# A graph network on one core: node chunks of unequal size, and the second chunk's pieces dealt out from the pipeline's filling steps on

**Profiler page.** The page is one execution under the profiler, slowest core; times in us unless marked ns, Lnnn a source line. Parts: engine busy times, 40 slices in busy tenths (PEclk is TensorE's granted clock), DMA queues, the critical chain, the costliest instruction groups (busy, mean ns, idle before and its releaser), DMA issues. The chain is left out here.

```text
span 1280.5 us, 23332 instructions
## 1 busy us (share of the span) xinstructions
PE 1103.7 (86%) x6032; PEld 679.1 (53%) x6032; DVE 880.2 (69%) x2408; ACT 539.7 (42%) x1130; POOL 831.3 (65%) x656
## 2 busy tenths in 40 slices
PE   6979999999999997967998999799879988777626
PEld 4523343333433334856775777578657775444315
DVE  7658888888888883235577677866687787766415
ACT  2125555555545552112464365534553654332203
POOL 2067777777777770003668788888688888888830
PEclk9989999999999997977997899779988997655558
DMA  7479989999898982003657677777677777777682
GB/s 252 191 236 296 312 292 301 303 305 303 298 303 286 313 285 77 1 1 61 86 81 109 98 105 106 108 105 107 88 104 113 108 110 110 112 111 109 78 190 90
DMA packets 193927, 212.69 MB, mean 166 GB/s; under 512 B 40068, under 2 KB 166534, under 8 KB 193084
## 3 DMA queue, kind: packets, MB, share of 16 engines
q0 software_dynamic: 72576, 127.44, 47.5%
q1 hardware_dynamic: 118860, 82.14, 22.8%
q10 hardware_dynamic: 2416, 2.18, 0.5%
HBM read 157.47 MB, written 54.18 MB: 165 GB/s over the span
## 5 line engine op out<-in xcount | busy, mean ns | idle before, releaser
L466 POOL DMA_INDIRECT acc_d<-slots,idx x216 | 340.6, 1577 | 195.4 <-ACT slots L614 116.2
L431 POOL DMA_INDIRECT slots<-P_d,idx x324 | 312.6, 965 | 161.2 <-issue 89.9
L1304 PE MATMUL bank<-slots 128*128 128x256 f32 x648 | 232.5, 493 | 80.1 <-DVE slots L999 42.3
L527 ACT ACTIVATE slots<-slots 128x512 f32<-128x512 f32 x324 | 199.0, 630 | 204.6 <-DVE slots L842 200.9
L842 DVE TENSOR_TENSOR slots<-slots,quad 128x512 f32<-128x512 f32 x324 | 208.0, 682 | 58.1 <-DMA slots<-P_d,idx 53.5
L1304 PEld LDWEIGHTS bank<-slots 128*128 128x128 f32 x648 | 141.6, 237 | 132.5 <-DVE slots L999 75.3
L466 POOL DMA_INDIRECT acc_d<-edges,idx x108 | 170.8, 1581 | 41.9 <-issue 30.1
L1163 PE MATMUL quad<-w1e,ea 128*128 128x512 f32 x328 | 156.4, 621 | 10.9 <-DVE flag L810 5.3
L1163 PE MATMUL quad<-w1e,w 128*128 128x512 f32 x320 | 148.0, 605 | 2.1 <-DVE slots L842 2.1
L1240 PE MATMUL bank<-hT,big 128*128 128x256 f32 (+1 forms) x480 | 113.0, 378 | 1.8 <-DVE aggT L929 1.8
L990 DVE TENSOR_TENSOR slots<-quad,y 128x256 f32<-128x256 f32 x81 | 34.4, 424 | 116.2 <-PE quad L1294 111.0
(11 more groups left out here) (184 smaller groups left out, 1517.3 us busy)
## 6 DMA issues: line engine op xcount, KB each, us to landing
key_row<-keys_d SPq DMA_DIRECT2D x162, 128.0 KB
ea<-eaT_in SPq DMA_DIRECT2D x41, 256.0 KB, 6.1
w<-eaT_in SPq DMA_DIRECT2D x40, 256.0 KB
big<-gates_in SPq DMA_DIRECT2D x19, 328.0 KB
acc_d<-aggT SPq DMA_DIRECT2D x4, 1408.0 KB, 9.3
slots<-P_d,idx POOLq DMA_INDIRECT x324
w1h<-dst_d SPq DMA_DIRECT2D x324, 8.0 KB
w1h<-G_d SPq DMA_DIRECT2D x324, 16.0 KB
```

The costliest lines, as they stand in the source:

```text
L431: gp.indirect_dma_start(slots[:, CU * r + u, :], None, P_d[:, :], bass.IndirectOffsetOnAxis(ap=idx[:, r, u:u + 1], axis=0)).then_inc(gathe ...
L466: gp.indirect_dma_start(acc_d[j], bass.IndirectOffsetOnAxis(ap=idx[:, q, j:j + 1], axis=0), sums[q][:, j, :], None, compute_op=ALU.add).th ...
L527: s.activation(slots[:, CU * r + u, :], slots[:, CU * r + u, :], ACT.Relu).then_inc(c_relu, 1)
L1304: last = mm(banks[4][:, (j % 2) * MSG:(j % 2 + 1) * MSG], eq[q][:, j, :], msg[q][:, j, :], start=True, stop=True)
```

**Timings so far.**

| what | value |
|---|---|
| median of 3 runs | 1281.34 us (1280.58 to 1282.35) |
| the profiled execution | 1282.41 us, span 1280.5 us |
| TensorE busy | 1103.7 us (86%) |
| VectorE busy | 880.2 us (69%) |
| ScalarE busy | 539.7 us (42%) |
| GpSimd busy | 831.3 us (65%) |
| scatters with addition (line 466) | 324, 511.4 us busy |

**Reference program.**

```python
h = relu(layernorm(x))
m = relu(concat(h[src], edge_attr) @ W1.T + b1) @ W2.T + b2
agg = segment_sum(m, dst)
gi, gh = agg @ W_ih.T + b_ih, h @ W_hh.T + b_hh
r, z = sigmoid(i_r + h_r), sigmoid(i_z + h_z)
n = tanh(i_n + r * h_n)
x = x + h + batchnorm((1 - z) * n + z * h)        # x1: the input of layer 1
h = relu(layernorm(x))
hs, hv = h[:, :128] @ w_in2f_s, h[:, 128:] @ w_in2f_v  # the table G_d, 128 wide
edge = products(hs[dst], hv[dst], y, filter(f_ij))     # 256 sums per edge
agg = segment_sum(edge, src)                           # scattered into acc_d
x = x + output_products(agg)
```

**Patch.** Chunks of the node update get the bounds 0, 256, 482, 738, 994, 1250, so that chunk 1 has 226 nodes and the others 256. Phases then begin at the groups 0, 14, 29, 45 and 62. Chunk 1's pieces are dealt over ten steps from step -2 on (its two pieces of node sums both in step -2, r of block 0 in step -1, eleven pieces in steps 0 to 7); chunks 2, 3 and 4 get 9, 10 and 11 steps. The layer norm ahead of layer 0 and the output stage keep their chunks of 256.

```diff
+CS = [0, 256, 482, 738, 994, N]
+NCC = len(CS) - 1
...
-FIRST = [0] + [int((NC * c - W - 12) * NE / (N * GE)) + 1 for c in range(1, NCH)] + [NG]
+FIRST = [0] + [int((CS[c] - W - 12) * NE / (N * GE)) + 1 for c in range(1, NCC)] + [NG]
...
+        def part(l, c):
+            return slice(CS[c], CS[c + 1]) if l else chunk(c)
+
+        def width(l, c):
+            return CS[c + 1] - CS[c] if l else size(c)
+
+        def tile_rows(t):
+            c, half = t // 2, (width(1, t // 2) + 1) // 2
+            return (CS[c], half) if t % 2 == 0 else (CS[c] + half, width(1, c) - half)
...
         PLAN = {}
-        for c in range(1, NCH):
-            first, steps = FIRST[c - 1], FIRST[c] - FIRST[c - 1]
-            room = max(steps - 6, 1)
+        for c in range(1, NCC):
+            first, last = FIRST[c - 1] if c > 1 else -2, FIRST[c]
+            room = max(last - first - 6, 1)
             work = [("nodes", 0), ("nodes", 1)] + [(kind, j) for j in range(KC) for kind in ("r", "z", "n")]
             for k, item in enumerate(work):
                 PLAN.setdefault(first + k * room // len(work), []).append((c,) + item)
             for k, kind in enumerate(("mean", "var", "table")):
-                PLAN.setdefault(first + steps - 5 + k, []).append((c, kind, 0))
+                PLAN.setdefault(last - 5 + k, []).append((c, kind, 0))
...
-                    v.tensor_scalar(near_f[:, own], base_f[:, own], float(NC * (c + 1) - W if c + 1 < NCH else N), None, ALU.min)
+                    v.tensor_scalar(near_f[:, own], base_f[:, own], float(CS[c + 1] - W if c + 1 < NCC else N), None, ALU.min)
...
-                        last = mm(banks[6 + half][:, NC * (j % 2):NC * (j % 2) + size(c)], w2[:, k, j * P:(j + 1) * P], aggT[:, k, chunk(c)], start=(k == 0), stop=(k == KC - 1))
+                        last = mm(banks[6 + half][:, NC * (j % 2):NC * (j % 2) + width(1, c)], w2[:, k, j * P:(j + 1) * P], aggT[:, k, part(1, c)], start=(k == 0), stop=(k == KC - 1))
```

More of the change, by code:

```diff
@@ L32 @@
 TR = NT // 3
-FIRST = [0] + [int((NC * c - W - 12) * NE / (N * GE)) + 1 for c in range(1, NCH)] + [NG]
-assert GATES >= 2 * KC * 3 * HD and NG == CI * CU + 1 and NG % 2 == 1 and NT == 3 * TR
+FIRST = [0] + [int((CS[c] - W - 12) * NE / (N * GE)) + 1 for c in range(1, NCC)] + [NG]
+assert GATES >= 2 * KC * 3 * HD and max(b - a for a, b in zip(CS, CS[1:])) <= NC and NG == CI * CU + 1 and NG % 2 == 1 and NT == 3 * TR
 def need(engine, semaphore, value):
@@ L236, in phase @@
         def phase(g):
-            return sum(g >= f for f in FIRST[1:NCH])
+            return sum(g >= f for f in FIRST[1:NCC])
         PLAN = {}
-        for c in range(1, NCH):
-            first, steps = FIRST[c - 1], FIRST[c] - FIRST[c - 1]
-            room = max(steps - 6, 1)
+        for c in range(1, NCC):
+            first, last = FIRST[c - 1] if c > 1 else -2, FIRST[c]
+            room = max(last - first - 6, 1)
             work = [("nodes", 0), ("nodes", 1)] + [(kind, j) for j in range(KC) for kind in ("r", "z", "n")]
@@ L370, in step @@
                 window_in(g, q)
-            for c in range(NCH):
+            for c in range(NCC):
                 first, last = FIRST[c], FIRST[c + 1]
@@ L496, in square @@
                 need(act, ln[l]["var"], c - 1 + l)
-                s.activation(sq[l][c % 2][:, :, 0:size(c)], dev[l][c % 2][:, :, 0:size(c)], ACT.Square).then_inc(ln[l]["sq"], 1)
+                s.activation(sq[l][c % 2][:, :, 0:width(l, c)], dev[l][c % 2][:, :, 0:width(l, c)], ACT.Square).then_inc(ln[l]["sq"], 1)
             def root(l, c):
@@ L501, in root @@
                 need(act, ln[l]["norm"], c - 1 + l)
-                s.activation(std[l][c % 2][:, 0:size(c)], banks[var_bank[l][c % 2]][:, 0:size(c)], ACT.Sqrt, bias=epsb[:, :]).then_inc(ln[l]["std"], 1)
+                s.activation(std[l][c % 2][:, 0:width(l, c)], banks[var_bank[l][c % 2]][:, 0:width(l, c)], ACT.Sqrt, bias=epsb[:, :]).then_inc(ln[l]["std"], 1)
             act.dma_start(src_i.bitcast(i32), a["srck"]).then_inc(edges_loaded, 16)
@@ L571, in gates_out @@
                 need(act, d_x1, n)
-                s.activation(gate[0][:, 0:size(c)], banks[7][:, 0:size(c)], ACT.Sigmoid, bias=b_rz[:, j:j + 1])
-                s.activation(gate[1][:, 0:size(c)], banks[7][:, NC:NC + size(c)], ACT.Sigmoid,
+                s.activation(gate[0][:, 0:width(1, c)], banks[7][:, 0:width(1, c)], ACT.Sigmoid, bias=b_rz[:, j:j + 1])
+                s.activation(gate[1][:, 0:width(1, c)], banks[7][:, NC:NC + width(1, c)], ACT.Sigmoid,
                              bias=b_rz[:, KC + j:KC + j + 1]).then_inc(d_sig, 1)
@@ L577, in candidate @@
                 act.wait_ge(d_t, KC * c + j + 1)
-                s.activation(cand[0][:, 0:size(c)], cand[0][:, 0:size(c)], ACT.Tanh, bias=b_ih[:, 2 * KC + j:2 * KC + j + 1]).then_inc(d_tanh, 1)
+                s.activation(cand[0][:, 0:width(1, c)], cand[0][:, 0:width(1, c)], ACT.Tanh, bias=b_ih[:, 2 * KC + j:2 * KC + j + 1]).then_inc(d_tanh, 1)
             def table_out(t):
@@ L582, in table_out @@
                 need(act, tb[1][f"st{t % 2}"], 16 * (t // 2))
-                s.activation(table[1][t % 2][0:rows(t), :], banks[table_bank[1][t % 2]][0:rows(t), 0:P], ACT.Copy, scale=float(P) ** -0.5).then_inc(tb[1]["out"], 1)
+                n0, n = tile_rows(t)
+                s.activation(table[1][t % 2][0:n, :], banks[table_bank[1][t % 2]][0:n, 0:P], ACT.Copy, scale=float(P) ** -0.5).then_inc(tb[1]["out"], 1)
                 act.wait_ge(tb[1]["out"], t + 1)
-                act.dma_start(G_d[t * P:t * P + rows(t), :], table[1][t % 2][0:rows(t), :]).then_inc(tb[1][f"st{t % 2}"], 16)
+                act.dma_start(G_d[n0:n0 + n, :], table[1][t % 2][0:n, :]).then_inc(tb[1][f"st{t % 2}"], 16)
             def node_part(c, kind, j):
@@ L710, in less_mean @@
                     need(dve, ln[l]["norm"], c)
-                v.tensor_tensor(dev[l][c % 2][:, :, 0:size(c)], xT[:, :, chunk(c)], banks[mean_bank[l][c % 2]][:, 0:size(c)].unsqueeze(1).broadcast_to([P, KC, size(c)]),
+                v.tensor_tensor(dev[l][c % 2][:, :, 0:width(l, c)], xT[:, :, part(l, c)], banks[mean_bank[l][c % 2]][:, 0:width(l, c)].unsqueeze(1).broadcast_to([P, KC, width(l, c)]),
                                 ALU.subtract).then_inc(ln[l]["dev"], 1)
             def normal(l, c):
-                r = std[l][c % 2][:, 0:size(c)]
+                r = std[l][c % 2][:, 0:width(l, c)]
                 dve.wait_ge(ln[l]["std"], c + 1)
@@ L719, in normal @@
                 dve.wait_ge(ln[l]["sq"], c + 1)
-                v.scalar_tensor_tensor(hT[:, :, chunk(c)], dev[l][c % 2][:, :, 0:size(c)], 0.0, r.unsqueeze(1).broadcast_to([P, KC, size(c)]),
+                v.scalar_tensor_tensor(hT[:, :, part(l, c)], dev[l][c % 2][:, :, 0:width(l, c)], 0.0, r.unsqueeze(1).broadcast_to([P, KC, width(l, c)]),
                                        ALU.max, ALU.mult).then_inc(ln[l]["norm"], 1)
@@ L928, in sums_out @@
                 for j in range(KC):
-                    last = v.scalar_tensor_tensor(aggT[:, j, chunk(c)], aggT[:, KC, chunk(c)], b2_col[:, j:j + 1],
-                                                  banks[6 + j // 2][:, NC * (j % 2):NC * (j % 2) + size(c)], ALU.mult, ALU.add)
+                    last = v.scalar_tensor_tensor(aggT[:, j, part(1, c)], aggT[:, KC, part(1, c)], b2_col[:, j:j + 1],
+                                                  banks[6 + j // 2][:, NC * (j % 2):NC * (j % 2) + width(1, c)], ALU.mult, ALU.add)
                 last.then_inc(d_agg2, 1)
             def reset_part(c, j):
-                n, r, cnd = KC * c + j, gate[0][:, 0:size(c)], cand[0][:, 0:size(c)]
+                n, r, cnd = KC * c + j, gate[0][:, 0:width(1, c)], cand[0][:, 0:width(1, c)]
                 dve.wait_ge(d_sig, n + 1)
                 dve.wait_ge(d_n, n + 1)
-                v.scalar_tensor_tensor(cnd, banks[6][:, NC:NC + size(c)], b_hh[:, 2 * KC + j:2 * KC + j + 1], r, ALU.add, ALU.mult).then_inc(d_step, 1)
+                v.scalar_tensor_tensor(cnd, banks[6][:, NC:NC + width(1, c)], b_hh[:, 2 * KC + j:2 * KC + j + 1], r, ALU.add, ALU.mult).then_inc(d_step, 1)
                 dve.wait_ge(d_step, 5 * n + 1)
-                v.tensor_tensor(cnd, cnd, banks[6][:, 0:size(c)], ALU.add).then_inc(d_t, 1)
+                v.tensor_tensor(cnd, cnd, banks[6][:, 0:width(1, c)], ALU.add).then_inc(d_t, 1)
             def update(c, j):
-                n, z, cnd, dif = KC * c + j, gate[1][:, 0:size(c)], cand[0][:, 0:size(c)], cand[1][:, 0:size(c)]
-                x1, h = xT[:, j, chunk(c)], hT[:, j, chunk(c)]
+                n, z, cnd, dif = KC * c + j, gate[1][:, 0:width(1, c)], cand[0][:, 0:width(1, c)], cand[1][:, 0:width(1, c)]
+                x1, h = xT[:, j, part(1, c)], hT[:, j, part(1, c)]
                 dve.wait_ge(d_tanh, n + 1)
@@ L1105, in chunk_mean @@
                 for k in range(KC):
```

(26 more changed lines are left out.)

**Predicted.** The prediction took GpSimd's scatters to set the pace, about 7.45 us a step, wherever TensorE keeps up, with losses where pieces are dense. It summed -11 + 8 + 4 us to near zero: 1280 us, likely 1272 to 1288.

**After the run.** Run time stayed within half a per cent, up by 0.34%.

The changed kernel took 1287.49 us (median of 6 runs, 1285.82 to 1289.37) against 1282.5 us of the kernel before in as many runs: a ratio of 1.0034, 95% interval 1.0021 to 1.0048. It is slower by about 4.4 us.

What follows compares the result with a forecast made beforehand.

Steps and rivals of the forecast that it cites:

- a sum near zero: Whole kernel: phase 0's gain and the extra costs of phases 1 and 3, about -11 + 8 + 4 us.
- phase 0 gains 11 us: Phase 0: loss of about 20 us before becomes 3 to 5 us excess plus a 4 to 5 us later start.
- the first scatter 4 to 5 us later: Start of phase 0: two node-sum pieces behind the first filling step's product delay the first scatter, before at 590.5 us.
- the 3 to 5 us forecast: Phase 0, steps 0 to 7: excess over the scatters' pace with 11 pieces of 3.3 us kept there.
- 9 steps in place of 11 for chunk 2 cost phase 1 8 us more: Phase 1: with only 9 steps, excess 15 us and loss 12 us, 8 us more than before.
- 3.4 us for a step's own products and 3.73 us a piece: TensorE costs read from phase 0's 10 us steps and the gate pieces, leaving 4.1 us a step for pieces.
- phase 3 with 256 nodes costs 4 us more: Phase 3: its chunk grows from 226 to 256 nodes over 11 steps, 4 us more.
- phase 2 nothing: Phase 2: stays as before, with 10 steps, excess 11 us and loss about 8 us.
- The slower case that was named: Phase 1 leaves no buffer slack; phases 2 and 3 lose 3 us more each, 1287 us; chance of slower overall 0.33.

**Why the prediction was wrong.**

**The forecast was a sum near zero, put at 1280 us, a little below the kernel before; the kernel became 4.4 us slower (1287.49 against 1282.5 us, 1.0034, interval 1.0021 to 1.0048). The step that failed is a term that the sum did not have: the new chunk of 226 nodes is stored into the table as two tiles of 113 rows, and these stores land late.** From the issue of the last store to the window loads that wait for it passed 10.8 us, 3.4 us before the change. SyncE issued the loads of later groups only behind these, and TensorE stood still for 4.2 us. With tiles of 128 and 98 rows and everything else of the change kept, the wait fell from 11.0 to 3.5 us and the kernel took 0.9988 of the time before (0.9975 to 1.0002); with 112 and 114 rows the wait was 3.7 us and the ratio 0.9997 (0.9982 to 1.0013). By these medians the store is worth 0.0037 to 0.0046 of the time, 4.7 to 5.9 us, which covers the whole loss. In the single profiled executions it is 3.1 to 3.5 us: from the first hidden product to the last group's first scatter the changed kernel took 650.5 us, those two kernels 647.4 and 647.0, and the kernel before 646.1.

**Why a wait that is 7.4 us longer cost so much.** Where TensorE keeps up, the scatters on GpSimd take 7.43 us a group. The late store reached them in two ways. First, scatters that were in flight landed late: while the 226 rows moved, nearly one at a time, over 8.1 us, four scatters each had the last of their 16 parts land 2.5 to 4.2 us behind the one before it (with 128 and 98 rows at most 0.11 us). The next scatter into the same accumulator had to wait, and group 11 took 9.25 us, against 7.43 with 128 and 98 rows. Second, TensorE lost its lead: the first sums of group 14 were copied only 1.85 us before the group's scatters began, against 5.13 us with 128 and 98 rows, 3.50 with 112 and 114, and 3.47 before the change. In that step the node sums of the next chunk hold TensorE, and the scatters ran dry: group 14 took 12.65 us, against 8.54, 10.67 and 10.54. Of the 4.1 us between 12.65 and 8.54, 3.3 are the lead, and the node sums, which took 8.59 us in place of 7.76, make up the rest. Against the kernel with 112 and 114 rows only 2.0 us remain, so the price of the lost lead is known to between 2 and 4 us. The same slow stores put alone into the old kernel, at its last boundary, behind which no pieces follow, cost only 0.75 us in the trace and a ratio of 1.0015 (1.0002 to 1.0028); the lead there was nearly twice as large (9.9 us against 5.5) and the wait shorter (8.8 us), so how much the missing pieces account for is not shown.

**The prediction said that phase 0 gains 11 us, with the first scatter 4 to 5 us later.** The delay was right: 4.6 us, counted from the first hidden product. The steps then lost more than the 3 to 5 us forecast: 7.8 us in groups 0 to 10, most of it in groups 0, 1, 5 and 6 (8.88, 8.19, 10.47 and 8.97 us). On TensorE a step with two pieces of 226 nodes takes 9.05 us from one hidden product to the next and a step with one 6.38 us; the average fits the pace, the two-piece steps don't. With the store out of the way phase 0 lost 7.9 us to the scatters' pace where it lost 20.3 before, and with the later start it gained about 7.8 us and not 11.

**It said that 9 steps in place of 11 for chunk 2 cost phase 1 8 us more.** This was sized from a cost of 3.4 us for a step's own products and 3.73 us a piece, both too high for these steps: a one-piece step of 256 nodes takes 6.40 us and a two-piece step 9.85 us, so a piece is 3.45 us and the rest 2.95 us. It also put the loss before at 4 us, where the trace has 6.5. In the three traces with the new bounds and a quick store phase 1 lost 7.4 us, 9.6 us (112 and 114 rows) and 6.9 us (old dealing): 0.4 to 3.1 us more than before. In the changed kernel it lost 12.0 us, so 2.4 to 5.0 us of these are the store's.

**It said that phase 3 with 256 nodes costs 4 us more, and phase 2 nothing.** In the changed kernel phase 3 lost 5.2 us in place of 2.0 (the prediction read 0), 3.2 more, and phase 2 lost 10.9 in place of 9.1 (it read 8).

**That the sum was near zero is partly luck.** Its terms (-11 + 8 + 4) make +1 us, while the forecast of 1280 us lay 1.3 us below the 1281.34 us known then. With a quick store the change measures -0.4 us (112 and 114 rows) to -1.5 us (128 and 98), and neither interval excludes no change. So the sum fits, but the gain of phase 0 and the cost of phase 1 were both put too high, and the errors cancel. Taken apart with quick stores, the dealing from the filling steps gains 3.7 us on the old bounds (0.9971, interval 0.996 to 0.9982), and the new bounds alone show no gain (1.0006, interval 0.9991 to 1.002). The slower case that was named, no slack left behind phase 1, gives 1287 us, nearly the measured time, by luck and not by its reason: with the dense dealing kept and the store quick, the loss is gone.

**What to carry to other kernels.**

When a tile's size changes, look at each transfer of it and at who waits for its landing: with two tiles of 113 rows 8.7 and 10.8 us passed from the last store's issue to the loads behind it, with 128 and 98 or 112 and 114 rows 3.3 to 3.7 us. Before a chunk that is not a whole tile is halved, check the row count that comes out: here 128 and 98 rows or 112 and 114 were quick and 113 and 113 were not. A wait in an in-order queue of loads is paid by every load behind it, scatters in flight beside the slow store landed late as well, and a pipeline that just lives on its lead pays again in its next dense step.

**What the runs showed of the hardware.**

With two stores of 113 rows of 512 bytes SyncE's wait for the table was 8.8 and 11.0 us; at the four boundaries of the kernel before, with 128 and 128 or 128 and 98 rows, as many bytes or more, it was 3.4 to 4.2 us. The 226 rows moved over 8.1 us (6.8 us in the old kernel), never more than two at once; the 256 rows of two whole tiles took 2.8 us, up to ten at once. The queue's packet counts fit one completion packet per engine used, and one engine for 113 rows: 2416, 2388 and 2408 packets with tiles of 128 and 98, 113 and 113, 112 and 114 rows. The 114 rows, 6 engines by that count, were no later than the 128 in the wait (3.7 against 3.6 us).

While the 113 rows moved, four scatters each had the last of their 16 parts land 2.5 to 4.2 us behind the one before it, 2.0 to 3.6 us in the old kernel with the same stores, and at most 0.11 us with 128 and 98 rows. This fits one busy engine that both share; the trace doesn't number the engines, so that step is an inference.
